# Dynamic 1x1 convolution with group norm: zero products out, loads of image 1 metered

**Trace summary.** The page is one execution under the profiler, slowest core; times in us unless marked ns, Lnnn a source line. Parts: engine busy times, 40 slices in busy tenths (PEclk is TensorE's granted clock), DMA queues, the critical chain, the costliest instruction groups (busy, mean ns, idle before and its releaser), DMA issues.

```text
span 308.6 us, 4105 instructions; the slowest of 8 cores (307.1 to 308.6 us)
## 1 busy us (share of the span) xinstructions
PE 272.1 (88%) x1472; PEld 142.7 (46%) x1472; DVE 211.4 (69%) x341; ACT 223.0 (72%) x311; POOL 177.1 (57%) x124
## 2 busy tenths in 40 slices
PE   0005799999999889999999999999999999999996
PEld 0003455555544435554555455554555455555554
DVE  2698795999989999766899869458698322222202
ACT  1002886999599498787795998876986987787830
POOL 0200000199768778665669787657499777666550
PEclk9999999999999999999999999999999999999999
DMA  7999999737556767756643777212311332333315
GB/s 180 306 322 319 274 318 285 261 121 238 158 153 208 225 220 246 260 205 238 209 150 119 230 241 243 107 55 82 119 56 65 119 134 106 119 120 121 120 59 181
DMA packets 33045, 56.26 MB, mean 182 GB/s; under 512 B 1280, under 2 KB 31488, under 8 KB 33024
## 3 DMA queue, kind: packets, MB, share of 16 engines
q1 hardware_dynamic: 33024, 55.99, 55.2%
HBM read 30.29 MB, written 25.69 MB: 181 GB/s over the span
## 4 chain that ended last, share of the span: by engine, by line
PE 46%; DVE 21%; ACT 13%; issue 9%; SPq 7%; DMA 4%; ACTq 0%; DVEq 0%
PE product L966 12%; PE product L968 12%; PE product L967 12%; DVE x_lo L679 8%; DVE mixed_weight L653 5%; ACT x_norm L311 4%; ACT y L330 4%; DMA weight<-wt 4%; SPq L275 3%; SPq L281 3%; ACT x_hi L321 2%; PE product L987 2%; DVE chunk_stats L479 1%; ACT w_hi L401 1%; PE product L1018 1%
## 5 line engine op out<-in xcount | busy, mean ns | idle before, releaser
L902 POOL TENSOR_TENSOR x_ring<-x_ring,y 128x448 f32<-128x448 f32 x108 | 173.9, 1628 | 98.1 <-ACT y L330 98.1
L966 PE MATMUL product<-x_hi,w_hi 128*128 128x448 f16 x400 | 141.0, 353 | 3.6 <-DVE x_lo L679 3.6
L967 PE MATMUL product<-x_lo,w_hi 128*128 128x448 f16 x400 | 141.0, 352 | 0.0
L968 PE MATMUL product<-x_hi,w_lo 128*128 128x448 f16 x400 | 141.0, 352 | 0.0
L330 ACT ACTIVATE y<-product,out_bias,out_scale 128x448 f32<-128x448 f32 x108 | 77.0, 717 | 29.3 <-PE product L968 29.3
L679 DVE TENSOR_TENSOR x_lo<-x_norm,x_hi 128x1792 f16<-128x1792 f32 x27 | 60.1, 2227 | 51.7 <-ACT x_hi L321 51.7
L311 ACT ACTIVATE x_norm<-x_ring,norm_bias,norm_scale 128x448 f32<-128x448 f32 x108 | 80.5, 751 | 0.0
L966 PEld LDWEIGHTS product<-x_hi,w_hi 128*128 128x128 f16 x400 | 39.4, 98 | 41.3 <-DVE x_lo L679 5.3
L968 PEld LDWEIGHTS product<-x_hi,w_lo 128*128 128x128 f16 x400 | 39.1, 98 | 36.5
L967 PEld LDWEIGHTS product<-x_lo,w_hi 128*128 128x128 f16 x400 | 39.1, 98 | 35.9
L479 DVE BATCH_NORM_STATS2 chunk_stats<-x_ring 128x6 f32<-128x448 f32 x84 | 45.4, 611 | 0.0
(11 more groups left out here) (116 smaller groups left out, 172.1 us busy)
## 6 DMA issues: line engine op xcount, KB each, us to landing
out<-x_ring SPq DMA_DIRECT2D x27, 896.0 KB, 4.2
x_ring<-x SPq DMA_DIRECT2D x21, 896.0 KB, 5.9
x_ring<-x SPq DMA_DIRECT2D x11, 448.0 KB, 10.5
weight<-wt SPq DMA_DIRECT2D x8, 512.0 KB, 12.1
x_ring<-x SPq DMA_DIRECT2D x6, 224.0 KB, 11.7
out<-x_ring SPq DMA_DIRECT2D x3, 224.0 KB, 2.1
params<-par SPq DMA_DIRECT2D x1, 326.0 KB, 13.5
out<-x_ring SPq DMA_DIRECT2D x2, 112.0 KB, 1.7
```

The lines of the kernel that those rows point to most:

```text
L902: nc.gpsimd.tensor_tensor(ring(f)[:, t], ring(f)[:, t], y[:, f % 2, t], ALU.add).then_inc(add_done, 1)
L966: nc.tensor.matmul(bank(f, o), whi[:, b % 2, o, t], hi, start=(t == 0), stop=False)
L967: nc.tensor.matmul(bank(f, o), whi[:, b % 2, o, t], lo, start=False, stop=False)
L968: ins = nc.tensor.matmul(bank(f, o), wlo[:, b % 2, o, t], hi, start=False, stop=(t == CT - 1))
```

**Timings so far.**

| what | value |
| --- | --- |
| time, median of 3 runs | 311.08 us (310.27 to 311.1) |
| the profiled execution's own time | 310.37 us |
| its span, slowest core (core 2) | 308.6 us |
| spans of the 8 cores | 307.1 to 308.6 us |
| granted TensorE clock | 1.000 on die 0, 0.999 on die 1 |
| PE busy | 272.1 us, 88% |
| DVE, ACT, POOL busy | 211.4, 223.0, 177.1 us |
| a load of 896 KB, issue to landing (median) | 5.9 us |
| a store of 896 KB, issue to landing (median) | 4.2 us |

**Reference program.**

```python
def _gn(v, G=32): ...            # group norm, 16 channels of 56 x 56 pixels in a group
def _L0_conv_ref(x, ...):        # x: (32, 512, 56, 56) f32
    pooled = jnp.mean(x, axis=(2, 3))
    h = relu(batch_norm(pooled @ fc_w.T))                    # 32 hidden units
    ch_att = sigmoid(h @ ch_w.T + ch_b)
    fl_att = sigmoid(h @ fl_w.T + fl_b)
    kn_att = softmax(h @ kn_w.T + kn_b)                      # 4 kernels
    agg_w = jnp.einsum('bk,koc->boc', kn_att, weight)        # a 512 x 512 weight for each image
    y = jnp.einsum('bchw,boc->bohw', x * ch_att[:, :, None, None], agg_w)
    return batch_norm(y * fl_att[:, :, None, None])
x = x + _L0_conv_ref(_gn(x), ...)
```

**Modification.** The tile of zeros and the 48 matmuls over it go. The loads of chunks 8 to 13 each wait for a count of finished products (`mm_done`: chunk 0's four products are 1 to 4, chunk 1's are 5 to 8). All six still stand ahead of the first store in SyncE's order.

```diff
-        zeros = sb("zeros", [P, P], f16)
...
-            for f in range(CHUNKS, RING):
+            load(CHUNKS)
+            for f, products in enumerate((1, 2, 4, 5, 7, 8), CHUNKS + 1):
+
+                sp.wait_ge(mm_done, products)
                 load(f)
...
-            step(nc.vector.memset(zeros[:, :], 0.0))
...
-            PACED = 48
-            paced = [0]
-
-            def pace(bank, weights):
-
-                if paced[0] < PACED:
-                    paced[0] += 1
-                    nc.tensor.matmul(bank[:, 0:P], weights, zeros[:, :], start=False, stop=False)
...
             def high(f, o, tiles=range(CT)):
...
                     nc.tensor.matmul(bank(f, o), whi[:, 0, o, t], hi_of(f)[:, t], start=(t == 0), stop=False)
-                    pace(bank(f, o), whi[:, 0, o, t])
...
             def weight_low(f, o, tiles=range(CT)):
...
                     nc.tensor.matmul(bank(f, o), wlo[:, 0, o, t], hi_of(f)[:, t], start=False, stop=False)
-                    pace(bank(f, o), wlo[:, 0, o, t])
...
             def low(f, o):
...
-                    if t < CT - 1:
-                        pace(bank(f, o), whi[:, 0, o, t])
                 ins.then_inc(mm_done, 1)
```

**Estimate beforehand.** The prediction took TensorE's work from its first product at 40.13 us, before image 1's preparation, to be on the path to the end. It summed 311.1 - 2.7 (zeros) + 0.2 (ScalarE) = 308.6 us, range 307.7 to 311.9 us.

**Outcome.** New time over old: 1.0083, so slower.

The change makes the kernel slower: the ratio to the kernel before is 1.0083, with a 95% interval of 1.0059 to 1.0107. The median was 313.83 us against 310.97 us, over 9 runs of each; three of the nine of the changed kernel (339 to 340 us) and one of the nine before (359.7 us) fell in a slow state and are left out of the ratio. The profiled execution took 312.63 us, its slowest cores spanned 310.8 us.

What follows compares the result with a forecast made beforehand.

Steps and rivals of the forecast that it cites:

- A zero matmul costs 0.056 us, 48 of them 2.7 us: TensorE in the opening, its work there on the path to the end: removing 48 zero matmuls saves 2.7 us.
- less 0.2 us for work of ScalarE that then comes last: ScalarE's absolute sums and the weights' high parts now come last: 0.2 us of the gain taken off.
- The gain is handed on to the end: VectorE and ScalarE, full from 60 to 68 us, start when TensorE's chain lets them, so they don't hold back the gain.
- The meter costs nothing on the path: Gated loads of image 1: last gate opens at about 60 us, chunk 10 lands by 62 us, at no cost.
- image 2's chunks are wanted only after 90 us: Loads of image 2 behind the first store: compute needs their chunks only after 90 us.
- the first store may queue behind two loads: First store, issued about 63 us instead of 66.0, may queue behind two loads where DMA share was 0.20.
- The strongest way to the other side: Denser TensorE work lowers the clock: ten microseconds at half lose 5 us, less 2.5 won: 313.6 us; slower by over 0.3%: 0.17.

**Why the prediction was wrong.**

The prediction was 308.6 us, faster, within 307.7 to 311.9 us. Measured was 313.8 us, slower by 0.8% (0.6 to 1.1%). The main cause is the gates, the waits put before the loads of image 1: they leave the DMA about 40% idle in the opening, 167 to 219 GB/s on the eight cores instead of 297 to 304 GB/s from 36 to 60 us. The loads put off push back the first store's landing, and with it every load of image 2 and the first of image 3. With the zeros taken out and no gates the kernel took 310.22 us, 0.3% less than before; the gates on top of that bring it to 0.8% more, so they cost about 1.1%, or 3.5 us (2.4 to 4.6 us by the intervals of the two ratios). The gates alone, with the zeros left in, were not timed at the full clock.

**A zero matmul costs 0.056 us, 48 of them 2.7 us, less 0.2 us for work of ScalarE that then comes last.** The sum of the two was right: from chunk 0's first product to chunk 2's first the opening took 20.0 us instead of 22.5 us on every core. The 0.2 us was not measured by itself.

**The gain is handed on to the end, since VectorE and ScalarE move forward with it.** This failed in part. They do move forward: TensorE's hidden layer of image 1 has a median of 82.9 us against 85.1 us. But the loads of chunks 19 to 21 do not. With the zeros out and no gates, four cores kept all of it (304.9 to 305.3 us, 307.1 to 308.6 us before), and four lost it again (307.1 to 308.5 us): VectorE waited 2.7 to 3.3 us for chunk 21 there, and TensorE 1.6 to 2.3 us at the hidden layer. Each pair of cores 0 and 1, 2 and 3, 4 and 5, 6 and 7 has one of either kind. The Trainium skill, page "HBM Reference", section "Specifications (TRN2)", says that the two cores of a domain share its bandwidth; the trace agrees as far as it goes, with chunk 21 asked for at 125.1 and 131.8 us on cores 0 and 1. That one core of a pair is late because of the other was not shown. The row that warned of this was in the trace before: VectorE on three of its cores already waited for a chunk load at 127 to 128 us, for 0.4 to 1.8 us. On core 0 (timeline of DVE, the kernel before):

```profile
127.98 2.21 DVE L479 BATCH_NORM_STATS2 chunk_stats<-x_ring 128x6 f32<-128x448 f32 x4 [1.75 <-DMA x_ring<-x]
```

**The meter costs nothing on the path, as image 2's chunks are wanted only after 90 us, and the first store may queue behind two loads in a stretch with a DMA share of 0.20.** This is the step that failed. For image 1 itself it held: no core's VectorE waited for one of its loads, and TensorE's wait at its hidden layer stayed 0.7 us. The queueing of the first store was foreseen too, but its size and its consequence were not. The first store to the next load took 9.1 to 11.6 us instead of 3.9 to 4.2 us. The store and load of one slot follow each other in one order, and once a store stands 0.4 us behind a load most rounds take 8 to 9 us (8.5 us on average on core 6), while TensorE needs 9.1 us for a chunk. So a round wears off about 0.6 us of a delay of 7 us against compute. It was still there at the eighth load, which came at 131.1 to 135.2 us instead of 126.7 to 130.3 us, while compute wanted it 2.5 us earlier than before. "Wanted after 90 us" looked at the first chunk of the chain; the one that counts is chunk 21, whose load goes out 60 us behind the chain's first. VectorE takes chunk 21's statistics ahead of image 2's variance, although image 2 has no use for them, so TensorE stood 2.0 to 3.2 us at image 2's hidden layer instead of 0.4 us. A kernel with these statistics taken later was not run. With the gates put in and the zeros left, a core at full clock showed the same chain: 2.6 us for chunk 21, 2.8 us at the hidden layer. With the later gates opened early, the slowest core waited as long (3.3 us) and the kernel was no faster than with the change (ratio to before 1.0066, 1.0041 to 1.0091), and most of the idle transfer time, the stretch ahead of the first gate, remained.

**The strongest way to the other side: the clock falls for a while because TensorE works denser beside the other engines, 313.6 us.** The time came out there, by another road. In the measured profile the granted clock is 1.00 through the whole opening. It falls only behind TensorE's idle wait at 143 to 147 us, to 0.50 from 146 to 150 us on the core quoted, the level of 1.2 GHz instead of 2.4, and six of eight cores show such a dip. The Trainium skill, page "TensorE: Matmul & The Clock Gate", section "Part 1: The HAM clock gate", says that the default is the throttled state and activity releases it; by that rule, the trace agrees: matmuls start 0.37 us apart behind the wait and 0.19 us apart again from 152.43 us on. Of the loss it is the smaller part as far as it can be told. With the wait filled by products of no use the clock held on seven cores of eight (a mean below 0.998 in 7 of 80 core spans, against 32 of 48 with the change), and the kernel still took 312.71 us, ratio 1.0062 (1.0034 to 1.0091) beside 1.0083 (1.0059 to 1.0107). By the middle values that is a quarter of the 0.8%, but the intervals overlap, so the clock's share is not settled.

The road that was foreseen was seen in other runs, in which the clock was lowered for every kernel. On one such chip, on core 0, the granted clock fell to 0.81 between 44 and 48 us with the zeros out and the loads back to back, between 56 and 60 us with the zeros out and the gates in, and only behind 60 us with zeros and gates in. On core 4 it was at 0.81 from 46 to 50 us already with the zeros out and the gates in, and not before 58 us with both in. By these profiles, one of each kernel, both the missing zeros and the full rate of the loads bring the fall forward; there is no trace of the kernel before beside them. In the runs at the full clock the same kernel without zeros and gates read 1.00 from 48 to 60 us on all eight cores. This road is no cause of the 313.8 us.

**What to carry to other kernels.**

A transfer that isn't needed yet is not free to be put off: look at the whole chain of transfers behind it, up to the last one that somebody waits for, and at how fast that chain can catch up. Here a round took 8.5 us where compute took 9.1 us, so a delay of 7 us was not made up in seven rounds. Where the transfers before had got out of such rounds, those of the changed kernel were still in them at 143 us. When a stage before such a chain is made shorter, ask at each later stage whether the data moves forward too, and read the slack from the core that has the least; and on an engine that works in order, statistics for the next image placed ahead of this image's result make the result wait for them.

**What the runs showed of the hardware.**

- A wait of TensorE of 2.2 us was already followed by the half clock on some cores (0.64 from 146 to 150 us on core 0 of the change, wait 2.24 us), and one of 2.26 us on core 5 of the same execution was not.
- A store of 896 KB landed 3.9 to 4.2 us after its issue with no load close ahead (the first store before), in 4 to 5.5 us when issued 2 to 4 us behind a load of the same size (core 2 before), and mostly in 8 to 9 us when issued 0.4 us behind one (7.9 to 8.5 us on core 6 of the change).
- The granted clock can stay at 0.81 for over 100 us, neither of the two levels: with the zeros out and the loads back to back, in one of the runs at a lowered clock, it read so from 48 to 200 us.
- Of two neighbouring cores, one can fall behind by 4 to 7 us in its loads while the other loses nothing (chunk 21 asked for at 125.98 and 132.45 us on cores 2 and 3, with zeros out and no gates; the same in the other three pairs).
